# Two dense layers of a recommender's top in three fp32r passes, with halves made in the last chunk

## What was changed

The two large dense layers are computed in three fp32r passes over high and low halves. ScalarE makes the high halves of the weights (five tiles of 128 x 512) and of `z` (three rows, as far as they are summed) in the last chunk, VectorE the low halves; the rest of `z` and the halves of `h1` are made behind it. The bias of the first layer becomes a row of ones of the contexts. `wt_hi` takes the place of `products`, `wt_lo` that of `shifted`, `z_lo` that of `z`, the halves of `h1` that of `parts`; `z_hi` is new.

```diff
-CTX = 16
+CTX = 16 + 1
+WT_TILES = 3 + 2
+HIGH_WT_AT = {(1, 1): 0, (1, 4): 1, (2, 1): 2, (2, 4): 3, (3, 1): 4}
+LOW_WT_AT = {(1, 1): 0, (1, 3): 1, (2, 1): 2, (2, 3): 3, (3, 1): 4}
+HIGH_Z_AT, LOW_Z_AT = {(2, 0): 0, (2, 3): 1, (2, 5): 2}, {(2, 2): 0, (3, 1): 1, (3, 2): 2}
...
+        def summed_z(row):
+            return slice(0, (B, PARTS[2][1] * CB - CB, PARTS[2][0] * CB)[row])
...
+            def low_wt(t):
+                dve.wait_ge(wt_hi_ready, t + 1)
+                nc.vector.tensor_tensor(wt_lo[:, t, :], shifted[:, t, :], wt_hi[:, t, :].bitcast(F32), ALU.subtract
+                                        ).then_inc(wt_lo_ready, 1)
+            def low_z(row, cols, before):
+                dve.wait_ge(z_hi_ready, before + 1)
+                nc.vector.tensor_tensor(z_lo[:, row, cols], z[:, row, cols], z_hi[:, row, cols].bitcast(F32), ALU.subtract
+                                        ).then_inc(z_lo_ready, 1)
...
+                        if last and (i, d) in LOW_WT_AT:
+                            low_wt(LOW_WT_AT[i, d])
+                        if last and (i, d) in LOW_Z_AT:
+                            low_z(LOW_Z_AT[i, d], summed_z(LOW_Z_AT[i, d]), LOW_Z_AT[i, d])
...
             reduce_parts(CHUNKS - 1, BLKS - 1)
+            low_z(1, slice(summed_z(1).stop, B), 3)
+            cols = slice(summed_z(2).stop, B)
+            dve.wait_ge(z_hi_ready, 5)
+            nc.vector.scalar_tensor_tensor(z_lo[:, 2, cols], z3_ps[:, 0:cols.stop - cols.start], bias2d[:, :],
+                                           z_hi[:, 2, cols].bitcast(F32), ALU.add, ALU.subtract).then_inc(z_lo_ready, 1)
+            for mt in range(N1 // 128):
+                dve.wait_ge(mlp_stored, mt + 1)
+                nc.vector.scalar_tensor_tensor(h1_lo[:, mt, :], banks[mt][:, :], 0.0, h1_hi[:, mt, :].bitcast(F32),
+                                               ALU.max, ALU.subtract).then_inc(h1_lo_ready, 1)
...
-            pe.wait_ge(mlp_loaded, 16 * 2)
-            pe.wait_ge(z1_biased, 1)
-            def mlp1(mt, rows):
+            pe.wait_ge(wt_lo_ready, WT_TILES)
+            pe.wait_ge(z_lo_ready, 3)
+            def mlp1(mt, row):
                 cols = slice(128 * mt, 128 * (mt + 1))
-                return nc.tensor.matmul(banks[mt][:, :], wt1_sb[:, rows, cols], z[:, rows, :],
-                                        start=False, stop=(rows == 2))
+                for w, x in ((wt_hi, z_hi), (wt_lo, z_hi), (wt_hi, z_lo)):
+                    mm = nc.tensor.matmul(banks[mt][:, :], w[:, row, cols], x[:, row, :],
+                                          start=False, stop=(row == 2 and x is z_lo))
+                return mm
...
-            pe.wait_ge(g_stored, BLKS * CHUNKS)
+            pe.wait_ge(z_lo_ready, 4)
             for mt in range(N1 // 128):
                 mlp1(mt, 1)
-            pe.wait_ge(z3_stored, 3)
+            pe.wait_ge(z_lo_ready, 5)
...
-                    mm = nc.tensor.matmul(a_ps[1 + mt][:, :], wt2_sb[:, kt, 128 * mt:128 * (mt + 1)], h1[:, kt, :],
-                                          start=(kt == 0), stop=(kt == N1 // 128 - 1))
+                    nc.tensor.matmul(a_ps[1 + mt][:, :], wt2_hi[:, kt, cols], h1_hi[:, kt, :], start=(kt == 0), stop=False)
+                    nc.tensor.matmul(a_ps[1 + mt][:, :], wt2_lo[:, kt, cols], h1_hi[:, kt, :], start=False, stop=False)
+                    if mt == 0:
+                        pe.wait_ge(h1_lo_ready, kt + 1)
+                    mm = nc.tensor.matmul(a_ps[1 + mt][:, :], wt2_hi[:, kt, cols], h1_lo[:, kt, :],
+                                          start=False, stop=(kt == N1 // 128 - 1))
...
+                        if last and (i, a) in HIGH_WT_AT:
+                            t = HIGH_WT_AT[i, a]
+                            act.wait_ge(mlp_loaded, 16 * 2)
+                            nc.scalar.copy(wt_hi[:, t, :], shifted[:, t, :]).then_inc(wt_hi_ready, 1)
+                        if last and (i, a) in HIGH_Z_AT:
+                            row = HIGH_Z_AT[i, a]
+                            if row == 0:
+                                act.wait_ge(z1_biased, 1)
+                            elif row == 1:
+                                act.wait_ge(g_stored, BLKS * (CHUNKS - 1))
+                            else:
+                                act.wait_ge(z3_stored, 2)
+                            nc.scalar.copy(z_hi[:, row, summed_z(row)], z[:, row, summed_z(row)]).then_inc(z_hi_ready, 1)
...
-            store_z3(2)
+            act.wait_ge(g_stored, BLKS * CHUNKS)
+            cols = slice(summed_z(1).stop, B)
+            nc.scalar.copy(z_hi[:, 1, cols], z[:, 1, cols]).then_inc(z_hi_ready, 1)
+            act.wait_ge(z3_ready, 3)
+            cols = slice(summed_z(2).stop, B)
+            nc.scalar.activation(z_hi[:, 2, cols], z3_ps[:, 0:cols.stop - cols.start], ACT.Identity, bias=bias2d[:, :]
+                                 ).then_inc(z_hi_ready, 1)
...
-                nc.scalar.activation(h1[:, mt, :], banks[mt][:, :], ACT.Relu, bias=bt1_sb[:, mt:mt + 1]
-                                     ).then_inc(mlp_stored, 1)
+                nc.scalar.activation(h1_hi[:, mt, :], banks[mt][:, :], ACT.Relu).then_inc(mlp_stored, 1)
```

More of the change, by code:

```diff
@@ L143, with build @@
 assert len(GATHER_AT) == GATHERS and len(FIRST_GATHER_AT) == GATHERS + HALF_G
-def build(nc, picks0, picks, tables, x_first, x_rows, w0a, w0b, w1, w2, biases, b1_row, ctx_in, wt1, wt1c, bt1, wt2, bt2, wt3,
+def build(nc, picks0, picks, tables, x_first, x_rows, w0a, w0b, w1, w2, biases, b1_row, ctx_in, wt1, wt1c, wt2, bt2, wt3,
           ident_in, mask_in, out):
@@ L150, in sb, with placed @@
             return stack.enter_context(nc.sbuf_tensor(name, shape, dt))
+        def placed(name, shape):
+            with nc.sbuf_tensor(name, shape, F32) as tensor:
+                return tensor
         def ps(name):
@@ L176, in build @@
         no_bias = sb("no_bias", [128, H])
-        bt1_sb = sb("bt1_sb", [128, N1 // 128])
         bt2_sb = sb("bt2_sb", [128, N2 // 128])
@@ L181, in build @@
         mask = sb("mask", [128, BLK_B])
-        shifted = sb("shifted", [128, QT, CW])
+        shifted = placed("shifted", [128, QT, CW])
+        wt_lo, ctx_place = sb("wt_lo", [128, WT_TILES, CW], F32R), sb("ctx_place", [128, QT - WT_TILES, CW])
         rows3 = sb("rows3", [PK, CW])
-        products = sb("products", [128, QT, CW])
+        products = placed("products", [128, QT, CW])
+        wt_hi, h2 = sb("wt_hi", [128, WT_TILES, CW], F32R), sb("h2", [128, N2 // 128, CW])
         x1_hi = sb("x1_hi", [128, 2, CW], F32R)
@@ L189, in build @@
         xt = sb("xt", [128, 2, BLKS, FIELDS])
-        parts = sb("parts", [128, 2, 2 + NA * GF, H])
+        parts = placed("parts", [128, 2, 2 + NA * GF, H])
+        h1_hi, h1_lo = sb("h1_hi", [128, N1 // 128, B], F32R), sb("h1_lo", [128, N1 // 128, B], F32R)
+        y_sb = sb("y_sb", [1, 2 * (2 + NA * GF) * H - 2 * N1 // 128 * B])[:, 0:B]
         left = sb("left", [128, H, PARTS_LEFT])
@@ L195, in build @@
         g_sb = sb("g_sb", [128, FIELDS, HB])
-        z = sb("z", [128, 3, B])
+        z = placed("z", [128, 3, B])
+        z_lo = sb("z_lo", [128, 3, B], F32R)
+        z_hi = sb("z_hi", [128, 3, B], F32R)
         w1_sb = g_sb[:, :, 0:H]
         w0b_sb = g_sb[0:PK, 0:QT, H:2 * H]
-        h1 = products[:, 0:N1 // 128, :]
-        h2 = products[:, N1 // 128:N1 // 128 + N2 // 128, :]
-        y_sb = products[0:1, N1 // 128 + N2 // 128, :]
         wt1_sb = shifted[:, 0:3, :]
-        wt2_sb = shifted[:, 3:5, :].rearrange("p a (t n) -> p (a t) n", n=N2)
-        wt1c_sb, ctx_sb = shifted[0:CTX_ROWS, 5, :], shifted[0:CTX_ROWS, 6, :]
+        wt2_sb = shifted[:, 3:WT_TILES, :].rearrange("p a (t n) -> p (a t) n", n=N2)
+        wt2_hi = wt_hi[:, 3:WT_TILES, :].rearrange("p a (t n) -> p (a t) n", n=N2)
+        wt2_lo = wt_lo[:, 3:WT_TILES, :].rearrange("p a (t n) -> p (a t) n", n=N2)
+        wt1c_sb, ctx_sb = ctx_place[0:CTX_ROWS, 0, :], ctx_place[0:CTX_ROWS, 1, :]
         wt1c_split, ctx_split = x1_lo[0:CTX_ROWS, 0, :], x1_hi[0:CTX_ROWS, 0, :]
@@ L246, in build @@
         ctx_cleared, ctx_hi_ready, ctx_lo_ready = sem("ctx_cleared"), sem("ctx_hi_ready"), sem("ctx_lo_ready")
+        wt_hi_ready, wt_lo_ready = sem("wt_hi_ready"), sem("wt_lo_ready")
+        z_hi_ready, z_lo_ready, h1_lo_ready = sem("z_hi_ready"), sem("z_lo_ready"), sem("h1_lo_ready")
         out_written = sem("out_written")
@@ L438, in _ @@
             load_x(2)
-            late = ((bt1_sb[:, :], bt1), (bt2_sb[:, :], bt2), (wt3_sb[:, :], wt3))
+            late = ((bt2_sb[:, :], bt2), (wt3_sb[:, :], wt3))
             for dst, src in late:
@@ L596, in body @@
                             dve.wait_ge(products_ready, QT * (CHUNKS - 1))
-                            nc.vector.memset(shifted[0:CTX_ROWS, 5:7, :], 0.0).then_inc(ctx_cleared, 1)
+                            nc.vector.memset(ctx_place[0:CTX_ROWS, :, :], 0.0).then_inc(ctx_cleared, 1)
```

(19 more changed lines are left out.)

## What the kernel has to compute

```python
def cin(X0, Xi, W, b):                        # X0 (512, 39, 16)
    Wr = W.reshape(128, 39, Xi.shape[1])
    return jnp.einsum('hjk,bjd,bkd->bhd', Wr, X0, Xi) + b[None, :, None]

Xi = e                                        # e: the looked up embeddings
for W, b in ((W0, b0), (W1, b1), (W2, b2)):
    Xi = cin(e, Xi, W, b)
    res.append(Xi.sum(axis=2))
z = jnp.concatenate(res, axis=1)              # (512, 384)
h = jnp.concatenate([z, dense_ctx], axis=1)   # (512, 400)
h = jnp.maximum(h @ W_top1 + b_top1, 0.0)     # (512, 512)
h = jnp.maximum(h @ W_top2 + b_top2, 0.0)     # (512, 256)
y = h @ W_top3                                # (512, 1)
```

## Baseline

| | |
|---|---|
| median of 3 runs | 667.33 us (667.11 to 667.49) |
| profiled execution: its time | 667.98 us |
| its span | 666.2 us |
| granted TensorE clock, mean | 0.995 |
| PE busy | 644.0 us (97%) |
| ACT busy | 480.6 us (72%) |
| DVE busy | 457.2 us (69%) |
| POOL busy | 497.3 us (75%) |

### One profiled run, no edit

How to read it: one execution, slowest core, us unless ns; L and a number is a source line. 1 busy time by engine, 2 the same in 40 slices (tenths; PEclk the granted TensorE clock), 3 DMA queues, 4 the chain that set the end, 5 groups by cost and what they waited for, 6 DMA issues and landing times.

```text
span 666.2 us, 11234 instructions
## 1 busy us (share of the span) xinstructions
PE 644.0 (97%) x2676; PEld 478.7 (72%) x2676; DVE 457.2 (69%) x1183; ACT 480.6 (72%) x1737; POOL 497.3 (75%) x467
## 2 busy tenths in 40 slices
PE   3599999999999999999999999999999999999998
PEld 1387677777777777777787777777777777779873
DVE  1467777778686968777725786868687777774820
ACT  1457678878787969697834787878796978784912
POOL 5888888979797988888844797979888885553620
PEclk9989999999999999999999999999999999999999
DMA  6643515151514234142400514132241404002000
GB/s 160 143 107 71 125 25 118 36 121 13 140 15 98 58 68 86 38 115 36 119 11 2 119 13 113 20 78 55 47 85 17 115 10 118 4 4 90 5 1 1
DMA packets 68263, 43.32 MB, mean 65 GB/s; under 512 B 49482, under 2 KB 61709, under 8 KB 66457
## 3 DMA queue, kind: packets, MB, share of 16 engines
q1 hardware_dynamic: 56870, 38.04, 25.1%
q0 software_dynamic: 5184, 1.29, 2.3%
q10 hardware_dynamic: 6158, 3.45, 2.0%
HBM read 39.58 MB, written 1.96 MB: 62 GB/s over the span
## 4 chain that ended last, share of the span: by engine, by line
PE 94%; DMA 3%; SPq 1%; DVE 1%; ACT 1%; issue 1%; POOL 0%; ACTq 0%
PE a_ps L704 40%; PE d_ps L704 25%; PE quad_ps L655 14%; PE g_ps L745 5%; PE quad_ps L758 5%; PE a_ps L871 1%; PE quad_ps L672 1%; DMA rows<-x_first 1%; DMA emb<-tables_dram,rows 1%; PE quad_ps L659 1%; PE d_ps L842 1%; DMA x_first<-emb 1%; DMA picks_sb<-picks_dram 1%; PE rows_ps L842 0%; PE a_ps L842 0%
## 5 line engine op out<-in xcount | busy, mean ns | idle before, releaser
L930 ACT ACTIVATE parts<-a_ps,xt 128x128 f32<-128x128 f32 x1536 | 424.2, 383 | 104.5 <-PE a_ps L704 101.2
L551 DVE SCALAR_TENSOR_TENSOR parts<-d_ps,xt,parts 128x128 f32<-128x128 f32 x704 | 201.8, 343 | 108.2 <-PE d_ps L704 107.8
L311 POOL TENSOR_TENSOR parts<-parts 128x512 f32<-128x512 f32 x128 | 163.8, 1297 | 97.8 <-ACT parts L930 97.0
L704 PE MATMUL a_ps<-w_hi,x_hi 128*128 128x512 f32 x384 | 181.5, 473 | 0.6 <-issue 0.6
L311 POOL TENSOR_TENSOR left<-parts 128x512 f32<-128x512 f32 x128 | 166.8, 1319 | 6.5 <-ACT parts L930 4.9
L285 POOL DMA_INDIRECT emb<-tables_dram,rows_now x150 | 144.6, 964 | 25.2 <-issue 17.9
L704 PE MATMUL a_ps<-w_hi,x_lo 128*128 128x512 f32 x384 | 152.3, 397 | 0.6 <-DVE x_lo L520 0.6
L704 PE MATMUL a_ps<-w_lo,x_hi 128*128 128x512 f32 x384 | 151.5, 395 | 0.0
L704 PE MATMUL d_ps<-w_hi,x_hi 128*128 128x512 f32 (+1 forms) x256 | 127.1, 496 | 0.0
L655 PE MATMUL quad_ps<-products,w_sb 117*128 117x512 f32 (+1 forms) x210 | 107.3, 591 | 0.0
L704 PE MATMUL d_ps<-w_lo,x_hi 128*128 128x512 f32 (+1 forms) x256 | 97.7, 382 | 0.6 <-ACT xt L908 0.6
(11 more groups left out here) (72 smaller groups left out, 426.1 us busy)
## 6 DMA issues: line engine op xcount, KB each, us to landing
shifted<-x_rows SPq DMA_DIRECT2D x45, 312.0 KB
shifted<-x_rows SPq DMA_DIRECT2D x45, 234.0 KB
diag<-xt SPq DMA_DIRECT2D x240, 4.9 KB
rows<-x_rows SPq DMA_DIRECT2D x45, 78.0 KB
emb<-tables_dram,rows_now POOLq DMA_INDIRECT x150, 3.2
w_sb<-w_dram SPq DMA_DIRECT2D x6, 384.0 KB
shifted<-x_first SPq DMA_DIRECT2D x12, 136.5 KB
g_sb<-w_dram ACTq DMA_DIRECT2D x2, 768.0 KB, 9.4
```

Of the source, the lines that this page charges most:

```text
L311: nc.gpsimd.tensor_tensor(to, parts[:, i % 2, now:now + GF, :], parts[:, i % 2, more:more + GF, :], ALU.add).then_inc(pool_added, 1)
L551: nc.vector.scalar_tensor_tensor(now, d_ps[d % D_RING][:, H * at:H * (at + 1)], xt[:, u, i, j:j + 1], before, ALU.mult, ALU.add).then_inc( ...
L704: return nc.tensor.matmul(bank[:, 0:H * len(fields)], x[:, u, 128 * i:128 * (i + 1)], w[:, fields[0]:fields[-1] + 1, :].rearrange("p j h - ...
L930: last = nc.scalar.activation(parts[:, i % 2, 2 + GF * a + at, :], a_ps[(NA * i + a) % A_RING][:, H * at:H * (at + 1)], ACT.Copy, scale=xt ...
```

## A guess before measuring

TensorE was taken to set the end, with ScalarE also without slack in the last two blocks. 5.0 us lost through ScalarE less 2.7 us gained gave +2.3 us: 669.5 us, range 666.2 to 671.4.

## Measured

| | before | after |
|---|---|---|
| median | 667.22 us (666.45 to 667.49, 4 runs) | 673.53 us (672.91 to 674.16, 4 runs) |
| profiled execution: its time | 667.98 us | 674.16 us |
| its span | 666.2 us | 672.3 us |
| PE / DVE / ACT / POOL busy | 644.0 / 457.2 / 480.6 / 497.3 us | 645.7 / 467.5 / 484.3 / 499.4 us |

What follows compares the result with a forecast made beforehand.

Steps and rivals of the forecast that it cites:

- The gain of 2.7 us from 17 matmuls at 0.16 us each: In the two dense layers, three fp32r passes take 0.70 us instead of 0.86; 17 of 20 matmuls gain, 2.7 us.
- The split of h1 behind the first layer: Between the dense layers, it should hide: ScalarE and VectorE each need about 0.7 us a tile, as TensorE does.
- ScalarE ends its staging 5.0 us late, and GpSimd's additions, the last reduction and g_block follow by as much: In the last chunk, ScalarE's eight copies move its last staging from 634.3 to near 639.4 us; all behind comes 5.0 us later.
- The wait for the weights: Ahead of group 3's staging, ScalarE's first copy waits about 0.7 us for weights whose transfer ends about 615.5 us.
- The step that failed: At the end of the last chunk, g_block waits for x2t, which comes 5.0 us later through ScalarE, GpSimd and VectorE's reduction.
- The strongest rival in the prediction: In the last chunk, ScalarE absorbs its copies, only the 2.7 us gain remains: 664.6 us; faster by over 0.2% had chance 0.13.

## Afterwards

### Why the prediction missed the size

The forecast was 669.5 us, slower by 2.3 us as the sum of 5.0 us lost in the last chunk and 2.7 us gained behind it. Measured were 673.5 us against 667.2, slower by 6.3 us. In the profiles the difference of 6.1 us is made up of 7.5 us lost in the last chunk, 1.2 us spread over the unchanged code ahead of it and 0.1 us at the start, less 2.7 us gained behind the last g_block (the pair of matmuls that TensorE makes from `x2t`, VectorE's reduced sum of a block).

**The main cause** is the making of the halves in the last chunk, and VectorE's share of it above all. With both kinds of halves left out, the kernel took 667.3 us, 0.9993 times before (0.9983 to 1.0003); there the 2.7 us gained were used up by the 1.2 us in unchanged code and by 1.3 us in the last chunk, where ScalarE waited 1.1 us for the contexts. With VectorE's low halves alone it took 673.1 us (1.0076), with ScalarE's high halves alone 671.6 us (1.0054), with both 673.5 us (1.0091). The two overlap in time, so they don't add up: the stretch from the g_block of the second last chunk's last block to the last g_block grew by 6.4 us with VectorE's halves alone, by 4.3 us with ScalarE's alone and by 7.5 us with both.

**The gain of 2.7 us from 17 matmuls at 0.16 us each** held: from the last g_block to the end the kernel took 25.4 us instead of 28.1. The split of h1 behind the first layer cost TensorE no wait.

**ScalarE ends its staging 5.0 us late, and GpSimd's additions, the last reduction and g_block follow by as much**: this holds as far as ScalarE is concerned. Its last staging ended 4.0 us late (639.6 us, less the 1.3 us by which the chunk began later), and with VectorE's subtractions left out the stretch up to the last g_block grew by 4.3 us, with g_block released by x2t. The estimate was 0.7 to 1 us too high. The terms that the prediction gave for it (4.0 us of copies, 1.1 us of staging and 0.7 us of waiting, less 1.0 to 1.5 us of idle time) add up to 4.3 to 4.8 us and not to 5.0. The wait for the weights was read too short: the second half of them landed at 616.9 us before the change and not at about 615.5, and the first copy began 1.4 us behind the end of `layer2`. That the total still came out near the 4.0 to 4.3 us measured is in part luck: by difference about 2.5 us and not 1.0 to 1.5 us went into ScalarE's idle time.

**The step that failed** is that the last g_block waits for x2t alone, which ScalarE sets through GpSimd. VectorE's eight subtractions stood in no term of the sum: they were put at nothing without a reason. Undisturbed they take about 0.6 to 0.7 us each, an estimate of 5.3 us in all; in the trace their durations add up to 7.8 us. VectorE's last product freed the banks of the dense layer at 643.0 us instead of 635.3 (1.3 us of this is the later start of the chunk). TensorE, which also waited for the low halves of `z` (the last was ready at 642.1 us), stood still for 3.1 us from 639.1 us on, and about 1.0 us after its restart its clock fell to 1.2 GHz for 3.3 us: matmuls start 0.43 us apart instead of 0.23, which costs about 1.5 us more. That is why g_block starts about 2 us after x2t is there (644.97 us). A kernel in which TensorE waits only for the halves that it needs next took 674.6 us, with the same idle time one tile later, so the wide wait isn't the cause.

**Why VectorE takes 7.8 us for 5.3.** GpSimd adds at the same time. The subtraction of 480 columns took 1.72 us in the change, 0.5 us behind the start of a GpSimd addition. In the kernel without ScalarE's copies a subtraction of 512 columns took 1.68 us, begun 0.2 us behind the start of an addition, and another 0.68 with GpSimd idle. There the subtraction of 480 columns took 0.65 us: it stands right behind another, which had begun 0.2 us ahead of the additions, and the pair of additions paid with 3.71 us (timelines of VectorE and GpSimd of that kernel):

```profile
638.15 0.65 DVE L594 TENSOR_TENSOR z_lo<-z 128x480 fp32r<-128x480 f32 x1
637.77 3.71 POOL L333 TENSOR_TENSOR left<-parts 128x512 f32<-128x512 f32 x2 [0.30 <-DVE x2t L585]
```

GpSimd pays in the change as well (pairs of additions):

```profile
637.09 2.97 POOL L333 TENSOR_TENSOR parts<-parts 128x512 f32<-128x512 f32 x2 [2.77 <-ACT parts L983]
640.03 3.26 POOL L333 TENSOR_TENSOR left<-parts 128x512 f32<-128x512 f32 x2
```

The same pairs took 2.55 and 2.53 us in the kernel before. The Trainium skill, page "SBUF — State Buffer", section "Who interferes with whom", says that a VectorE instruction with two SBUF inputs contends with a GpSimd instruction that reads SBUF, calls the pair of ports that they share an exclusive lock, and says that the order of issue decides who blocks. The traces agree: the subtractions of 1.72 and 1.68 us came behind an addition, the pair of additions of 3.71 us came behind a subtraction. The products, with one input in PSUM, keep their 0.34 us beside GpSimd, and the subtractions, with both in SBUF, don't. How much time would be left without the contention wasn't tried.

**A part that no step of the prediction had: 1.2 us spread over code that the change doesn't touch.** It is read from the start of the first g_block to that of the last one of the second last chunk (547.7 us before, 548.9 after). The change drops a bias tile of 16 bytes a partition, and the tiles behind it move. The kernel before with only that move took 668.7 us, 1.0015 times before (1.0006 to 1.0025), and its profile slows by 0.23% over blocks of unchanged code (245.69 us from g_block 4 to 31 instead of 245.13), as the change does (0.25%); with the 16 bytes put back the changed kernel took 672.1 us (1.0056), and that stretch was as short as before (245.15 us). Which of the moved tiles it is stays open.

**The strongest rival in the prediction was that ScalarE absorbs the copies, with 664.6 us.** ScalarE stood idle for 9.66 us behind the start of `layer2`, up to the landing of the weights at 617.5 us, and had hardly any idle time from 617.6 us to the end of its staging, so this did not occur. A first copy that doesn't hold up the staging of group 3 while it waits for the weights wasn't tried.

### What to carry to other kernels

Work that is "put into the gaps" has to be summed for each engine that gets some of it, over the stretch in which it must be done, with the times that it has beside its neighbours: here ScalarE was counted and VectorE was not, and either alone was enough to lose more than the 2.7 us that the cheaper passes gave. Before making halves ahead, compare the price (eight copies of 0.5 us and eight subtractions of 0.65 us) with what the passes give back (17 times 0.16 us): the copies and subtractions would cost nothing only where both engines idle, as ScalarE did for 7.2 us and VectorE for 9.7 us around the `layer2` of the last chunk before the change. Whether the halves could be made there wasn't tried. If a tile is removed, keep the starts of those behind it, or measure the move by itself.

### What the runs showed of the hardware

- A shift of 16 bytes a partition in the start of tiles changed the rate of unchanged code. The page's group of the first pass, kernel after and kernel with the 16 bytes put back:

```profile
L750 PE MATMUL a_ps<-w_hi,x_hi 128*128 128x512 f32 x384 | 183.0, 477 | 2.4 <-ACT parts L983 1.7
```

```profile
L751 PE MATMUL a_ps<-w_hi,x_hi 128*128 128x512 f32 x384 | 181.8, 474 | 1.9 <-ACT parts L984 1.1
```

  The mechanism isn't shown. From 100 to 330 us the time from the start of a second pass into `a_ps` to that of the third is on average 0.233 us with the tiles where they were before the change and 0.2344 us with the shift.
- A load of 17 rows of 2 KB is slow. DMA of the kernel after and of the kernel before from 606 to 630 us in 40 slices of 0.6 us, with the six loads of the contexts and their weights at the end:

```profile
GB/s 27 0 8 0 8 8 8 8 8 8 8 82 82 338 440 430 416 375 27 24 27 24 27 24 27 24 27 24 27 24 24 27 10 0 0 0 0 0 0 0
```

```profile
GB/s 8 0 8 8 8 8 8 8 8 82 195 317 420 399 403 417 178 99 3 0 0 0 0 0 0 0 0 0 0 0 0 0 0 0 0 0 27 0 0 0
```

  With 17 rows a tail of 27 GB/s runs from 616.8 to 625.8 us; with 16 rows there is none. The Trainium skill, page "DMA: Bandwidth & Descriptors", section "Why a DMA increments its semaphore by 16 and not by 1", states that a hardware-queued DMA uses the largest number of engines up to 16 that divides the slowest dimension, thus one engine for 17 rows and 16 for 16; the rates agree with that. In the change itself ScalarE came too late to wait for it; without the halves it waited 1.1 us.
- TensorE's clock fell to 1.2 GHz for some microseconds around three holes: in the change about 1.0 us after the end of 3.1 us of standing still, without ScalarE's copies around 1.96 us of it (where it had stood in short pieces before too), and with the row-by-row waits right behind 3.04 us. In the change this added about 1.5 us to the 3.1 us of the hole. It doesn't follow every hole: without VectorE's halves TensorE stood for 1.85 us ahead of the last g_block and the clock stayed at 1.00.
